# First loads of four expert stages issued in the routing stage before, with spare TensorE products beside the last scatters

## The chip, the cores and the metric

The kernel runs on one core of a Trainium2 chip. The metric is the device time of one execution in microseconds. Engines: PE (TensorE), DVE (VectorE), ACT (ScalarE), POOL (GpSimd) and SP (SyncE, which here only issues DMAs and waits).

## What is computed

Tokens `x` (16 sequences of 512, width 128, so 8192 tokens) pass six layers, each with a residual:

```python
x = x + 0.5 * _L0_ffn_ref(_layernorm(x), ...)   # to_a, a: 8 experts, top 2, capacity 2458
x = x + _L0_attn_ref(_layernorm(x), ...)        # att: causal attention
x = x + 0.5 * _L0_ffn_ref(_layernorm(x), ...)   # (routing inside att), b
x = x + 0.5 * _L1_ffn_ref(x, ...)               # to_c, c: 8 experts, top 2, own layernorm
x = x + _L1_attn_ref(_layernorm(x), ...)        # ssm: convolutions and a state-space scan
x = x + 0.5 * _L1_ffn_ref(x, ...)               # (routing inside ssm), d

# an expert layer, for each token and its two experts:
h  = gelu(row @ W1[e] + b1[e])                  # 128 -> 512
ye = h @ W2[e] + b2[e]                          # 512 -> 128
out = sum over the two experts of ye * gate
```

All arithmetic is in float32, apart from a few 0/1 tables in bfloat16.

## The kernel before

The program is a chain of stages (class `Stage`): load, to_a, a, att, b, to_c, c, ssm, d, end. Each stage writes its program for every engine and ends at a barrier of all engines (L162 and L165 in the waits), behind which its semaphores are cleared and its memory is given to the next stage.

**Routing** (class `Router`) is part of four stages: to_a and to_c (`route_stage`), att (`attention_stage`) and ssm (`scan_stage`). For each group of 128-token tiles, DVE finds the two experts of each token and a row for it in the DRAM tensor `xslots`, and POOL scatters the rows there (`pool_one`, L473: one indirect DMA for each tile and choice; 16 of them in the last group of to_a and to_c, 8 in the last group of att and ssm). After the last group DVE works out the tables (`dve_tables`): `pad_row` (L513; where the rows of each expert end), and from it `block_row` (L542; the first row of each of 71 blocks of 256 or 128 rows) and `owner` (L545; the expert of each block).

SP closes the stage (`sp_pads`): it waits for `pad_row` (L559), reads eight numbers of it (L561, `value_load`, a read from SBUF into a register of SP), writes eight pads of empty rows behind the experts' rows (L565, 131 KB each), and waits until the scatters (`sp_landed`) and the pads (L568) have landed. With `first` set (to_a and att) the landing of the scatters is waited for ahead of the pads, otherwise (to_c and ssm) behind them.

**An expert stage** (`blocks_stage`: a, b, c, d) runs over the 71 blocks with a ring of four buffers (`RING`). For each block SP reads two numbers (L891, L892) and issues three loads: the rows `xs` (L896, 131 KB), the expert's weights `W` (L899, 514 KB: 128 partitions of `PACK` = 1028 numbers) and the bias `b2` (L900, 64 KB). The first four blocks are loaded at once, later ones as buffers come free. PE flips the rows (L930), DVE copies them to `xT` (L977, or L975 with gamma and beta in c and d), PE multiplies with W1 (L939), ACT takes the gelu (L961; its first act in the stage is a table load), PE multiplies with W2 (L948), DVE adds bias and gate (L996, L999), and POOL scatters the results (L918). On PE the second product of a block stands behind the flip of the next block. `W`, `b2` and `xs` are tiles of the stage.

In the scan (`scan_stage`) L1804 (POOL) writes `HC`, which PE sums, and ACT, PE and POOL use `pre`; both are tiles of that stage. `keep_busy` (L1447) issues products whose result nobody reads.

The order of the work is the order in which each engine's program is written, with semaphores between them; nothing is planned by a scheduler.

Of the kernel before, what the change touches and what calls it, by code (L numbers as in the profile page):

```python
# [19 lines left out]
P = 128  # L20
# [169 lines left out]

class Norm:
# [60 lines left out]
class Router:  # L252
# [4 lines left out]
    def __init__(self, st, k, first, psT, psL, psP, sizes=None, ring=False):  # L257
# [8 lines left out]
        self.zeroed, self.tabled, self.counted = st.sem("r_zeroed"), st.sem("r_tabled"), st.sem("r_counted")  # L266
# [209 lines left out]
    def dve_tables(self, nc, dve, chain, st):  # L476
# [68 lines left out]
        nc.vector.tensor_copy(k.owner[:, :], owner_f[:, :])  # L545
# [23 lines left out]

# [55 lines left out]
def route_stage(nc, k, name, source, first, x=None, here=(), blank=(), w=None):  # L625
# [3 lines left out]
    with Stage(nc, name) as st:  # L629
# [80 lines left out]
        def _(pe):  # L710
# [5 lines left out]
            for s in range(last + 1):  # L716
                if G and s + 2 <= last:
                    G.pe(nc, pe, s + 2, s % 2, (s + 2) // 2, psG)
                if s < last:
                    R.pe_1a(nc, pe, s + 1, s + 1)  # L720
                R.pe_2(nc, pe, s, s)
                if s < last:
                    R.pe_1b(nc, pe, s + 1, s + 1)

        @block.gpsimd
        def _(pool):
            R.pool_start(pool)
            for s in range(last + 1):
                R.pool(pool, s, s)

        @block.sync
        def _(sp):
# [15 lines left out]
            R.sp_pads(nc, sp, empty[:, :], cleared)  # L748
# [98 lines left out]
def blocks_stage(nc, k, name, pack, down_bias, gelu, target, affine=False):  # L847
# [3 lines left out]
    with Stage(nc, name) as st:  # L851
        sem, sb, pb = st.sem, st.sb, st.pb
        w_ready = [sem(f"w_ready{i}") for i in range(RING)]
        x_ready = [sem(f"x_ready{i}") for i in range(RING)]
# [3 lines left out]
        W = sb("W", [P, RING, PACK])  # L858
        b2 = sb("b2", [P, RING, 1, D])
        xs = sb("xs", [P, RING, SPREAD, ROW])  # L860
# [28 lines left out]
        def _(sp):  # L889
            def load(j, q, waits):  # L890
                r = sp.value_load(k.block_row[0:1, bass.ds(j, 1)], min_val=0, max_val=DUMP)  # L891
                e = sp.value_load(k.owner[0:1, bass.ds(j, 1)], min_val=0, max_val=EXPERTS - 1)  # L892
                if waits:
                    sp.wait_ge(x_flipped, j - RING + 1)
                    sp.wait_ge(g_ready, j - RING + 1)
                sp.dma_start(xs[:, q, 0:parts(j), :], k.xslots[bass.ds(r, rows(j)), :].rearrange("(p s) d -> p s d", p=P)).then_inc(x_ready[q], 16)  # L896
                if waits:
                    sp.wait_ge(y_ready, j - RING + 1)
                sp.dma_start(W[:, q, :], pack[bass.ds(e, 1), :, :].rearrange("a p n -> (a p) n")).then_inc(w_ready[q], 16)  # L899
                sp.dma_start(b2[:, q, 0, :], down_bias[bass.ds(e, 1), :].to_broadcast([P, D])).then_inc(w_ready[q], 16)  # L900

            for q in range(RING):
                load(q, q, False)
            with sp.Fori(1, TURNS) as t:
                for q in range(RING):
                    load(t * RING + q, q, True)
            for j in range(BIGS, NBLK):
                load(j, j % RING, True)
# [99 lines left out]
def attention_stage(nc, k, wqkv, source):  # L1008


    with Stage(nc, "att") as st:
# [32 lines left out]
        def _(sp):  # L1044
# [3 lines left out]
            R.sp_pads(nc, sp, empty[:, :], cleared)  # L1048

        @block.gpsimd  # L1050
        def _(pool):
            R.pool_start(pool)
            for g in range(len(pairs)):
                R.pool(pool, g, g % 2)

        @block.tensor
        def _(pe):
# [125 lines left out]
            places(g)  # L1183

# [191 lines left out]
def scan_stage(nc, k, source):  # L1376
# [4 lines left out]
    with Stage(nc, "ssm") as st:  # L1381
# [4 lines left out]
        pre = sb("pre", [P, 2 * DT, SEQ])  # L1386
# [5 lines left out]
        dA, H, HC = (sb(n, [P, r, DT, SEQ]) for n, r in (("dA", RA), ("H", RH), ("HC", RP)))  # L1392
# [28 lines left out]
        def _(sp):  # L1421
# [17 lines left out]
            R.sp_pads(nc, sp, empty, cleared)  # L1439
# [3 lines left out]
        def _(pe):  # L1443
# [182 lines left out]
            R.pe_2(nc, pe, LAST, 1)  # L1626

# [150 lines left out]
        def _(pool):  # L1778
# [39 lines left out]
            R.pool(pool, LAST, 1)  # L1818
# [111 lines left out]
def macaron_kernel(nc, x, consts, l0_pack, l1_pack, l0_b2, l1_b2, wqkv, l0_bg, l0_wg, l1_wg, gamma, beta, w_in, taps, w_x, w_dt, w_out, col, conv_gates, out):  # L1930
    k = Core()
    with ExitStack() as ctx:
# [22 lines left out]
        k.col, k.gates, k.A = sb("col", [P, DT, 4 + STATES]), sb("gates", [P, 2]), sb("A", [P, DT, STATES])  # L1955
        k.bc_rows = nc.dram_tensor("bc_rows", [2, 2 * STATES, SEQ], F32, kind="Internal").ap()
# [5 lines left out]
        route_stage(nc, k, "to_a", None, True, x, here, (back["a"], back["b"]),  # L1962
                    {"in": w_in, "taps": taps, "x": w_x, "dt": w_dt, "out": w_out, "col": col, "gates": conv_gates})
        blocks_stage(nc, k, "a", l0_pack, l0_b2, ACT.Gelu_apprx_tanh, back["a"])
        attention_stage(nc, k, wqkv, back["a"])
        blocks_stage(nc, k, "b", l0_pack, l0_b2, ACT.Gelu_apprx_tanh, back["b"])
        route_stage(nc, k, "to_c", back["b"], False)
        blocks_stage(nc, k, "c", l1_pack, l1_b2, ACT.Gelu, back["c"], affine=True)
        scan_stage(nc, k, back["c"])
        blocks_stage(nc, k, "d", l1_pack, l1_b2, ACT.Gelu, back["d"], affine=True)  # L1970
# [53 lines left out]
```

## Time and profile before

| | us |
|---|---|
| median of 3 runs | 3206.42 (3205.97 to 3215.06) |
| profiled execution, its own time | 3207.38 |
| its span | 3205.5 |

| engine | busy us | share | instructions |
|---|---|---|---|
| PE | 2442.0 | 76% | 12596 |
| DVE | 2044.4 | 64% | 5988 |
| ACT | 1553.6 | 48% | 3085 |
| POOL | 1747.6 | 55% | 1361 |

The shares are means over stages that differ much. The expert stages begin at about 232, 896, 1411 and 2884 us of the span and take some 270 us each; the scan takes most of the time between 1700 and 2880 us. The table load of ACT at L961 is the first instruction behind a barrier that opens an expert stage. A granted clock of 1.00 is TensorE at 2.4 GHz, 0.50 at 1.2 GHz.

### The profile page before, as it was taken

The numbers are of one execution on the slowest core, as the hardware profiler recorded it, in microseconds if no ns is written. First come the engines' busy times: TensorE is split into PE (matmuls) and PEld (weight loads), VectorE is DVE, ScalarE is ACT, GpSimd is POOL, SyncE is SP. The second block draws the span as 40 slices with busy tenths as digits, with TensorE's granted clock in tenths as the row PEclk, the third lists the DMA queues.
The fourth block names the chain that finished last, engine by engine and source line by source line (L and its number), as shares of the span: only waits on it lengthen the run. The fifth ranks groups of instructions, "written<-read, shape, count | busy, mean of one in ns | idle before, by whom it ended". The sixth has DMA issues, their size and how long they took to land. (4 is left out here: it accounts for less than half of the span.)

```text
span 3205.5 us, 47558 instructions
## 1 busy us (share of the span) xinstructions
PE 2442.0 (76%) x12596; PEld 1708.8 (53%) x12596; DVE 2044.4 (64%) x5988; ACT 1553.6 (48%) x3085; POOL 1747.6 (55%) x1361
## 2 busy tenths in 40 slices
PE   3219996766379975439997988889888889769993
PEld 3308984655368863338883333334333334338883
DVE  4334445654444444334443999999999999974445
ACT  2205553654235544315544667666666666524552
POOL 4654441244535435644442667777777777764442
PEclk9999998988589987569998999999999999989997
DMA  9127774110167752147772444343344443327777
GB/s 305 57 67 221 215 216 126 44 54 30 36 193 220 217 170 93 56 121 221 213 216 88 140 142 147 131 136 134 134 140 146 135 134 136 131 60 222 221 215 243
DMA packets 265952, 474.58 MB, mean 148 GB/s; under 512 B 36292, under 2 KB 179480, under 8 KB 265681
## 3 DMA queue, kind: packets, MB, share of 16 engines
q1 hardware_dynamic: 223552, 400.63, 41.4%
q0 software_dynamic: 33664, 67.98, 6.0%
q10 hardware_dynamic: 8592, 4.33, 0.4%
q8 instruction: 58, 0.95, 0.1%
q14 instruction: 86, 0.70, 0.1%
HBM read 378.44 MB, written 96.18 MB: 148 GB/s over the span
## 5 line engine op out<-in xcount | busy, mean ns | idle before, releaser
L1804 POOL TENSOR_TENSOR ssm_HC<-ssm_H,ssm_BC 128x1024 f32<-128x1024 f32 x255 | 600.0, 2353 | 263.2 <-DVE ssm_psX L1870 126.6
L1539 PE MATMUL ssm_psY<-ssm_HC,ident 128*128 128x512 f32 x1020 | 506.6, 620 | 107.9 <-POOL ssm_HC L1804 106.0
L1699 ACT ACTIVATE ssm_dA<-ssm_delta,A 128x511 f32<-128x511 f32 x512 | 332.9, 710 | 153.1 <-DVE ssm_H L1879 132.1
L1539 PEld LDWEIGHTS ssm_psY<-ssm_HC,ident 128*128 128x128 f32 x1020 | 185.5, 192 | 373.7 <-issue 188.2
L1877 DVE TENSOR_TENSOR_SCAN ssm_H<-ssm_dA,ssm_psX 128x512 f32<-128x512 f32 x256 | 309.2, 1208 | 0.0
L1879 DVE TENSOR_TENSOR_SCAN ssm_H<-ssm_dA,ssm_psX 128x512 f32<-128x512 f32 x256 | 304.6, 1190 | 0.0
L473 POOL DMA_INDIRECT xslots<-att_r_xn,att_r_idx x128 | 128.4, 1003 | 243.8 <-DVE att_r_idx L453 205.6
L918 POOL DMA_INDIRECT a_back<-a_yr,a_to_row x135 | 131.1, 971 | 160.0 <-DVE a_yr L999 122.4
L918 POOL DMA_INDIRECT b_back<-b_yr,b_to_row x135 | 131.1, 971 | 158.3 <-DVE b_yr L999 121.7
L918 POOL DMA_INDIRECT c_back<-c_yr,c_to_row x135 | 131.1, 971 | 153.3 <-DVE c_yr L999 120.6
L918 POOL DMA_INDIRECT d_back<-d_yr,d_to_row x135 | 131.1, 971 | 151.0 <-DVE d_yr L999 117.2
L961 ACT ACTIVATE c_H<-c_psH,c_W 128x256 f32<-128x256 f32 (+1 forms) x284 | 116.8, 463 | 140.8 <-PE c_psH L939 135.0
L961 ACT ACTIVATE a_H<-a_psH,a_W 128x256 f32<-128x256 f32 (+1 forms) x284 | 116.5, 463 | 140.7 <-PE a_psH L939 134.4
L473 POOL DMA_INDIRECT xslots<-to_c_r_xn,to_c_r_idx x128 | 127.0, 992 | 105.9 <-issue 39.1
L961 ACT ACTIVATE b_H<-b_psH,b_W 128x256 f32<-128x256 f32 (+1 forms) x284 | 116.2, 463 | 138.5 <-PE b_psH L939 131.2
L961 ACT ACTIVATE d_H<-d_psH,d_W 128x256 f32<-128x256 f32 (+1 forms) x284 | 116.1, 463 | 138.4 <-PE d_psH L939 131.1
L473 POOL DMA_INDIRECT xslots<-to_a_r_xn,to_a_r_idx x128 | 127.3, 995 | 93.9 <-DVE to_a_r_idx L453 54.3
L1870 DVE TENSOR_TENSOR ssm_psX<-ssm_ux,ssm_BC 128x512 f32<-128x512 f32 x256 | 175.9, 687 | 0.0
L1865 DVE TENSOR_TENSOR ssm_psX<-ssm_ux,ssm_BC 128x512 f32<-128x512 f32 x256 | 173.3, 677 | 0.6
L1475 PE MATMUL ssm_psA<-ssm_hT,Wtap 128*128 128x512 f32 x360 | 166.3, 605 | 6.5 <-ACT ssm_hT L1633 6.3
L473 POOL DMA_INDIRECT xslots<-ssm_r_xn,ssm_r_idx x128 | 130.6, 1020 | 35.6 <-issue 21.7
L948 PE MATMUL a_psY<-a_W,a_H 128*128 128x128 f32 x1080 | 136.2, 277 | 6.6 <-issue 3.3
(608 smaller groups left out, 5805.3 us busy)
## 6 DMA issues: line engine op xcount, KB each, us to landing
ssm_BC<-bc_rows SPq DMA_DIRECT2D x128, 1024.0 KB
a_W<-in_l_pack SPq DMA_DIRECT2D x71, 514.0 KB
b_W<-in_l_pack SPq DMA_DIRECT2D x71, 514.0 KB
c_W<-in_l_pack SPq DMA_DIRECT2D x71, 514.0 KB
d_W<-in_l_pack SPq DMA_DIRECT2D x71, 514.0 KB
a_xs<-xslots SPq DMA_DIRECT2D x64, 131.0 KB
b_xs<-xslots SPq DMA_DIRECT2D x64, 131.0 KB
c_xs<-xslots SPq DMA_DIRECT2D x64, 131.0 KB
```

The lines of the kernel that those rows point to most:

```text
L473: pool.indirect_dma_start(out=self.k.xslots[:, :], out_offset=bass.IndirectOffsetOnAxis(ap=self.ids(s, b)[:, i:i + 1].bitcast(U32), axis=0 ...
L918: pool.indirect_dma_start(out=target[:, :], out_offset=bass.IndirectOffsetOnAxis(ap=to_row[:, q, s:s + 1].bitcast(U32), axis=0), in_=yr[:, ...
L948: last = nc.tensor.matmul(psY[:, b, s * D:(s + 1) * D], H[:, b, f, s * P:(s + 1) * P], W[:, q, HIDDEN + f * D:HIDDEN + (f + 1) * D], start ...
L961: nc.scalar.activation(H[:, b, f, 0:rows(j)], psH[:, f, 0:rows(j)], gelu, bias=W[:, q, HIDDEN + FT * D + f:HIDDEN + FT * D + f + 1]).then_ ...
L1475: last = nc.tensor.matmul(out, Wtap[:, c, t, dt * P:(dt + 1) * P], hT[:, PAD - back:PAD - back + SEQ], start=(t == 0), stop=(t == TAPS - 1))
L1539: last = nc.tensor.matmul(psY[:, dt, :], k.ident[:, :], HC[:, n % RP, dt, :], start=(n == 0), stop=(n == NB - 1))
L1699: last = nc.scalar.activation(dA[:, n % RA, dt, 1:], delta[:, b, dt, 1:], ACT.Exp, scale=A[:, dt, n:n + 1])
L1804: nc.gpsimd.tensor_tensor(HC[:, n % RP, :, :], H[:, n % RH, :, :], BC[:, n // CHUNK % SLOTS, 1, n % CHUNK:n % CHUNK + 1, :].to_broadcast([ ...
L1865: nc.vector.tensor_tensor(psX[:, 0, :], ux[:, 0, :], BC[:, c % SLOTS, 0, n % CHUNK, :], ALU.mult).then_inc(dBx_half, 1)
L1870: nc.vector.tensor_tensor(psX[:, 1, :], ux[:, 1, :], BC[:, c % SLOTS, 0, n % CHUNK, :], ALU.mult).then_inc(dBx_done, 1)
L1877: nc.vector.tensor_tensor_scan(H[:, n % RH, 0, :], dA[:, n % RA, 0, :], psX[:, 0, :], 0.0, ALU.mult, ALU.add).then_inc(h_half, 1)
L1879: nc.vector.tensor_tensor_scan(H[:, n % RH, 1, :], dA[:, n % RA, 1, :], psX[:, 1, :], 0.0, ALU.mult, ALU.add).then_inc(h_ready, 1)
```

## The change

A class `Ahead` holds the semaphores of an expert stage's loads and issues them. `W`, `b2` and `xs` become tiles of the whole program. `sp_pads` now waits, ahead of the pads, for a new semaphore `listed` (given when `owner` is written), then issues the weights and biases of the first four blocks and reads their rows' numbers; behind the wait for the pads it issues the four row loads. It doesn't wait for these loads: the expert stage does. The expert stage no longer loads its first four blocks. In the scan `HC` lies in the memory of `W`, and `pre` in that of `xs` and `b2`. POOL gives a signal (`ending`) ahead of the sixth scatter from the end, and PE then runs 10 (to_a), 13 (att) or 8 (to_c, ssm) products whose result nobody reads; those of att have 384 columns, the others 512.

```diff
+class Ahead:
+    def __init__(self, nc, k, name, pack, down_bias):
+        self.k, self.pack, self.down_bias = k, pack, down_bias
+        self.w_ready = [nc.alloc_semaphore(f"{name}_w_ready{q}") for q in range(RING)]
+        self.x_ready = [nc.alloc_semaphore(f"{name}_x_ready{q}") for q in range(RING)]
...
+    def weights(self, sp, e, q):
+        sp.dma_start(self.k.W[:, q, :], self.pack[bass.ds(e, 1), :, :].rearrange("a p n -> (a p) n")).then_inc(self.w_ready[q], 16)
+        sp.dma_start(self.k.b2[:, q, :, :], self.down_bias[bass.ds(e, 1), :].rearrange("(b a) d -> b a d", b=1).to_broadcast([P, 1, D])).then_inc(self.w_ready[q], 16)
+
+    def rows(self, sp, r, q, n):
+        sp.dma_start(self.k.xs[:, q, 0:n, :], self.k.xslots[bass.ds(r, n * P), :].rearrange("(p s) d -> p s d", p=P)).then_inc(self.x_ready[q], 16)
+
+    def owner(self, sp, j):
+        return sp.value_load(self.k.owner[0:1, bass.ds(j, 1)], min_val=0, max_val=EXPERTS - 1)
+
+    def row(self, sp, j):
+        return sp.value_load(self.k.block_row[0:1, bass.ds(j, 1)], min_val=0, max_val=DUMP)
...
-    def pool(self, pool, s, b):
+    def pool(self, pool, s, b, closing=False):
         for i in range(self.copies(s)):
+            if closing and i == self.copies(s) - 6:
+                pool.sem_inc(self.ending, 1)
             self.pool_one(pool, s, b, i)
+
+    def pe_warm(self, nc, pe, out, rhs, times):
+        pe.wait_ge(self.ending, 1)
+        for _ in range(times):
+            nc.tensor.matmul(out, self.k.ident[:, :], rhs, start=True, stop=True)
...
-        nc.vector.tensor_copy(k.owner[:, :], owner_f[:, :])
+        nc.vector.tensor_copy(k.owner[:, :], owner_f[:, :]).then_inc(self.listed, 1)
...
-    def sp_pads(self, nc, sp, empty, cleared):
+    def sp_pads(self, nc, sp, empty, cleared, ahead):
         sp.wait_ge(self.tabled, 1)
         sp.wait_ge(cleared, 1)
         at = [sp.value_load(self.k.pad_row[0:1, e:e + 1], min_val=0, max_val=DUMP - BLOCK) for e in range(EXPERTS)]
+        sp.wait_ge(self.listed, 1)
+        for q in range(RING):
+            ahead.weights(sp, ahead.owner(sp, q), q)
+        first_rows = [ahead.row(sp, q) for q in range(RING)]
         if self.first:
             self.sp_landed(sp)
         for r in at:
...
         if not self.first:
             self.sp_landed(sp)
         sp.wait_ge(self.zeroed, EXPERTS * 16)
+        for q, r in enumerate(first_rows):
+            ahead.rows(sp, r, q, SPREAD)
...
+            R.pe_warm(nc, pe, psT[:, 0:SEQ], R.xnT[:, 0:SEQ], 10 if first else 8)
...
+            R.pe_warm(nc, pe, psT[:, 0:3 * P], W[:, :, :].rearrange("p a d -> p (a d)"), 13)
...
+            R.pe_warm(nc, pe, psX[:, 0, :], Wtap[:, 0, 0:2, :].rearrange("p a c -> p (a c)"), 8)
...
-            for q in range(RING):
-                load(q, q, False)
             with sp.Fori(1, TURNS) as t:
                 for q in range(RING):
-                    load(t * RING + q, q, True)
+                    load(t * RING + q, q)
...
-        pre = sb("pre", [P, 2 * DT, SEQ])
+        pre = k.shared[:, :].rearrange("p (g t) -> p g t", g=2 * DT)
...
-        dA, H, HC = (sb(n, [P, r, DT, SEQ]) for n, r in (("dA", RA), ("H", RH), ("HC", RP)))
+        dA, H = (sb(n, [P, r, DT, SEQ]) for n, r in (("dA", RA), ("H", RH)))
+        HC = k.W[:, :, :].rearrange("p q n -> p (q n)")[:, 0:RP * DT * SEQ].rearrange("p (r a t) -> p r a t", r=RP, a=DT)
```

## Rows read from the trace of the kernel before

**Rows 1.** Windows, stage a: stretch, length, busy us by engine, clock, DMA share, GB/s.
```profile
300.00:500.00 200.00, 193.02 (x1311) 175.85 (x1310) 92.60 (x364) 101.04 (x219) 98.06 (x101) 1.00 0.76 215
```

**Rows 2.** Timeline, to_a to a: start us, length us, engine, line, operation, operands.
```profile
211.26 0.20 DVE L545 CAST owner<-to_a_r_owner_f 128x71 int32<-128x71 f32 x1
...
221.37 0.97 POOL L473 DMA_INDIRECT xslots<-to_a_r_xn,to_a_r_idx  x1 [0.30 <-issue]
223.84 4.45 SPq L565 DMA_DIRECT2D xslots<-to_a_empty  x8
232.38 1.28 ACT L961 ACT_TABLE_LOAD   x1 [16.57 <-PEq L165]
233.53 0.38 SPq L896 DMA_DIRECT2D a_xs<-xslots  x1
234.09 0.35 SPq L899 DMA_DIRECT2D a_W<-in_l_pack  x1
234.63 0.33 SPq L900 DMA_DIRECT2D a_b<-in_l_b  x1
...
235.69 0.69 PE L930 MATMUL a_psX<-ident,a_xs 128*128 128x128 f32 x2 [54.72 <-DMA a_xs<-xslots]
236.28 0.34 SPq L896 DMA_DIRECT2D a_xs<-xslots  x1
236.42 0.42 DVE L977 COPY a_xT<-a_psX 128x256 f32<-128x256 f32 x1 [19.17 <-PE a_psX L930]
...
238.22 3.62 PE L939 MATMUL a_psH<-a_xT,a_W 128*128 128x256 f32 x8 [1.83 <-DMA a_b<-in_l_b]
```

**Rows 3.** Timeline, att to b.
```profile
888.07 4.00 SPq L565 DMA_DIRECT2D xslots<-att_empty  x8
...
893.83 0.20 DVE L545 CAST owner<-att_r_owner_f 128x71 int32<-128x71 f32 x1
...
896.41 1.28 ACT L961 ACT_TABLE_LOAD   x1 [27.60 <-PEq L165]
...
902.27 3.78 PE L939 MATMUL b_psH<-b_xT,b_W 128*128 128x256 f32 x8 [1.98 <-DMA b_b<-in_l_b]
```

**Rows 4.** Timeline, to_c to c.
```profile
1387.21 4.73 SPq L565 DMA_DIRECT2D xslots<-to_c_empty  x8
...
1394.49 0.20 DVE L545 CAST owner<-to_c_r_owner_f 128x71 int32<-128x71 f32 x1
...
1406.85 0.97 POOL L473 DMA_INDIRECT xslots<-to_c_r_xn,to_c_r_idx  x1 [0.30 <-issue]
1410.81 1.28 ACT L961 ACT_TABLE_LOAD   x1 [51.88 <-PEq L165]
...
1416.54 3.78 PE L939 MATMUL c_psH<-c_xT,c_W 128*128 128x256 f32 x8 [1.68 <-DMA c_b<-in_l_b]
```

**Rows 5.** Timeline, ssm to d, with the second block's first product.
```profile
2880.44 0.20 DVE L545 CAST owner<-ssm_r_owner_f 128x71 int32<-128x71 f32 x1
...
2883.55 1.28 ACT L961 ACT_TABLE_LOAD   x1 [20.93 <-PEq L165]
...
2890.05 3.78 PE L939 MATMUL d_psH<-d_xT,d_W 128*128 128x256 f32 x8 [2.37 <-DMA d_b<-in_l_b]
...
2895.67 1.89 PE L939 MATMUL d_psH<-d_xT,d_W 128*128 128x256 f32 x8
```

**Rows 6.** Waits of SP at the end of att: us in total, times, longest.
```profile
SPq L162 <- DMA xslots<-att_empty: 3.0, 1, 3.0
```

**Rows 7.** Windows, end of ssm and opening of b; columns as in rows 1.
```profile
899.60:906.00 6.40, 4.42 (x11) 3.20 (x12) 0.98 (x5) 1.42 (x3) 0.00 (x0) 0.50 0.93 267
2866.00:2870.00 4.00, 0.00 (x0) 0.00 (x0) 3.52 (x24) 0.00 (x0) 1.88 (x2) 0.50 0.05 17
```

**Rows 8.** Timeline of PE, end of ssm: six products of 512 columns, two instructions each.
```profile
2850.42 5.40 PE L1447 MATMUL ssm_psX<-Wtap,ident 128*128 128x512 f32 x12
```

**Rows 9.** The page: busy tenths of DVE in 40 slices of the span.
```profile
DVE  4334445654444444334443999999999999974445
```

More of the change, by code:

```diff
@@ L622, with route_stage @@
 STEPS = [SEQ_TILES, SEQ_TILES] + [2 * SEQ_TILES] * (TILES // SEQ_TILES // 2 - 1)
-def route_stage(nc, k, name, source, first, x=None, here=(), blank=(), w=None):
+def route_stage(nc, k, name, source, first, ahead, x=None, here=(), blank=(), w=None):
     with Stage(nc, name) as st:
@@ L844, in _, with blocks_stage @@
             nc.vector.tensor_copy(k.ident_bf[:, :], raw[:, 2 * P:3 * P])
-def blocks_stage(nc, k, name, pack, down_bias, gelu, target, affine=False):
+def blocks_stage(nc, k, name, ahead, gelu, target, affine=False):
     with Stage(nc, name) as st:
         sem, sb, pb = st.sem, st.sb, st.pb
-        w_ready = [sem(f"w_ready{i}") for i in range(RING)]
-        x_ready = [sem(f"x_ready{i}") for i in range(RING)]
+        st.sems.extend(ahead.sems())
+        w_ready, x_ready, W, b2, xs = ahead.w_ready, ahead.x_ready, k.W, k.b2, k.xs
         stored = [sem(f"stored{i}") for i in range(RING)]
@@ L889, in _, with load @@
         def _(sp):
[L890 to L900, printed above, removed]
-            for q in range(RING):
-                load(q, q, False)
+            def load(j, q):
+                r, e = ahead.row(sp, j), ahead.owner(sp, j)
+                sp.wait_ge(x_flipped, j - RING + 1)
+                sp.wait_ge(g_ready, j - RING + 1)
+                ahead.rows(sp, r, q, parts(j))
+                sp.wait_ge(y_ready, j - RING + 1)
+                ahead.weights(sp, e, q)
             with sp.Fori(1, TURNS) as t:
                 for q in range(RING):
-                    load(t * RING + q, q, True)
+                    load(t * RING + q, q)
             for j in range(BIGS, NBLK):
-                load(j, j % RING, True)
+                load(j, j % RING)
         @block.gpsimd
@@ L1961, in macaron_kernel @@
         load_stage(nc, k, x, here, consts, l0_bg, (l0_wg, l1_wg), gamma, beta)
-        route_stage(nc, k, "to_a", None, True, x, here, (back["a"], back["b"]),
+        ahead = Ahead(nc, k, "a", l0_pack, l0_b2)
+        route_stage(nc, k, "to_a", None, True, ahead, x, here, (back["a"], back["b"]),
                     {"in": w_in, "taps": taps, "x": w_x, "dt": w_dt, "out": w_out, "col": col, "gates": conv_gates})
[L1964 to L1970, printed above, removed]
+        blocks_stage(nc, k, "a", ahead, ACT.Gelu_apprx_tanh, back["a"])
+        ahead = Ahead(nc, k, "b", l0_pack, l0_b2)
+        attention_stage(nc, k, wqkv, back["a"], ahead)
+        blocks_stage(nc, k, "b", ahead, ACT.Gelu_apprx_tanh, back["b"])
+        ahead = Ahead(nc, k, "c", l1_pack, l1_b2)
+        route_stage(nc, k, "to_c", back["b"], False, ahead)
+        blocks_stage(nc, k, "c", ahead, ACT.Gelu, back["c"], affine=True)
+        ahead = Ahead(nc, k, "d", l1_pack, l1_b2)
+        scan_stage(nc, k, back["c"], ahead)
+        blocks_stage(nc, k, "d", ahead, ACT.Gelu, back["d"], affine=True)
         end_stage(nc, k, back["d"], out)
```

27 lines of the change are left out of this document (15 added, 12 removed).

## Prediction

> **What bounds the kernel now.** I read the windows of an expert stage first. Between 300 and 500 us, in the middle of stage a, TensorE is busy 193.0 of 200 us [rows 1]. An expert stage therefore lasts as long as TensorE needs for its 71 blocks, and a block that starts earlier or later moves the whole stage by as much. The routing stages end at a barrier, and the change touches only what lies around these four barriers: the end of to_a, att, to_c and ssm, and the opening of a, b, c and d. So the timeline around each barrier comes next, engine by engine. Three marks are to be found in each: when DVE writes `owner` (L545), when the barrier opens (the table load of ACT is the first thing behind it), and when the first product with weights (L939) starts.
>
> In stage a [rows 2] the barrier opens at 232.38. SP reads two numbers and issues the first rows at 233.53, the weights at 234.09, the bias at 234.63; the rows are flipped at 235.69 and L939 starts at 238.22, 5.84 us behind the barrier. In b it is 5.86 [rows 3], in c 5.73 [rows 4], in d 6.50 [rows 5]. This is what the change can win. Ahead of the barrier the four stages differ, and that decides. In to_a `owner` is there at 211.46, long before the last scatter (issued at 221.37) has landed and the pads start at 223.84. In to_c it is there at 1394.69, and the last scatter is issued at 1406.85. In att it is there only at 894.03, when the pads had been going out since 888.07; in ssm at 2880.64, 2.9 us before the barrier opens. In these two the tables are the last or nearly the last thing of the stage.
>
> **Prices.** All from [rows 2]: a DMA issue of SP takes 0.55 us (233.53 to 234.09, 234.09 to 234.63). From the bias issue (234.63) to the next rows (236.28) lie one issue and two reads of a number, 1.65, so a read is 0.55 too. Eight pads took 4.45 us in to_a, 4.00 in att, 4.73 in to_c. Their landing was waited for 3.0 us in att [rows 6], so from there (892.07 + 3.0 = 895.07) to the open barrier (896.41) it is 1.3 us. From the first flip (235.69) over the copy (236.42 + 0.42) L939 could start after 1.2 us, with the slower affine copy of c and d an estimated 1.3; with 0.1 for the start that is 1.3 and 1.4.
>
> **The change part by part.** *Wait on `listed`, weights ahead.* SP waits for `owner`, then for each of four blocks reads one number and issues weights and bias: 4 x 1.65 = 6.6 us. Four reads of rows follow, 2.2 us. Queued behind these on SP are, in att, to_c and ssm, all eight pads, then the wait for their landing, then the four row loads (4 x 0.55 = 2.2 us), then the barrier, for which every engine waits. So the chain from `owner` to the open barrier is 6.6 + 2.2 + pads + 3.0 + 2.2 + 1.3.
>
> *Stage a.* 211.46 + 8.8 = 220.3 is before 223.84: the new work is hidden under the last scatters, with 3.5 us to spare. Only the row loads come on top: the barrier opens at 232.38 + 2.2 = 234.6, L939 starts at 235.9 in place of 238.2: -2.3 us. If scatters land later beside the weights it is up to 1 us less.
>
> *Stage b.* 894.03 + 8.8 + 4.0 + 3.0 + 2.2 + 1.3 = 913.3, L939 at 914.6 in place of 902.27: +12.4 us.
>
> *Stage c.* 1394.69 + 8.8 + 4.7 + 3.0 + 2.2 + 1.3 = 1414.7, L939 at 1416.1 in place of 1416.54: -0.4 us. Pads that were long landed here now end later than the scatters do, and that eats the gain.
>
> *Stage d.* 2880.64 + 8.8 + 4.2 + 3.0 + 2.2 + 1.3 = 2900.1 (4.2 lies between the pads of att and to_c), L939 at 2901.5 in place of 2890.05: +11.5 us.
>
> *Bytes.* Four weights and biases are 4 x (128 x 1028 + 128 x 128) x 4 = 2.37 MB. At the 267 GB/s of b's opening [rows 7] they take 8.9 us, about as long as SP needs until the first pad, but they start some 2 us behind their issue. So the pads, which go through the same SP queue, may be held by nothing or by up to 2.1 us in b, c and d each; I take 0.7 each, since most bytes are through when the pads come: +2.1.
>
> *Spare products.* They start at the sixth scatter from the end. A scatter follows the next at 0.97 + 0.30 us [rows 2], so in to_a at about 215, in to_c at 1400.5. A product of 512 columns costs 5.40 / 6 = 0.90 us at full pace [rows 8] and about twice that at half pace (first L939 of d 3.78, second 1.89 [rows 5]). The 8 to 13 products, part of them at half pace, last some 8 to 12 us and are over before SP is through, so they delay nothing; that excludes a loss. What they could gain is a first L939 at full pace: 3.78 - 1.89 = 1.9 us per stage. But between them and the opening TensorE would sit idle for about 10 us in to_a, 5 in to_c, over 20 in att and ssm. In ssm of before, six such products ended at 2855.8 [rows 8], and the granted clock of 2866 to 2870 was 0.50, the lower of the two levels, 1.2 GHz [rows 7]; it was still 0.50 at b's opening. So I take nothing, and up to 1.9 us per stage as the other end.
>
> *Moved tiles.* `HC`, `pre`, `W`, `xs` and `b2` get other addresses. The trace of before has no row for that. In the scan DVE is at 9 tenths in almost every slice [rows 9] and in the loop works on none of the moved tiles; I take nothing, with 2 us either way. The new semaphore steps of DVE and POOL are two; I take them at nothing.
>
> The sum: -2.3 + 12.4 - 0.4 + 11.5 + 2.1 = +23.3 us. Against the profiled execution (span 3205.50, its own time 3207.38) that is 3230.7; the median of the three runs is 1 us lower, so I forecast 3230 us. What is late next in all four stages is SP.
>
> **Rivals.** *Faster: the loads are hidden everywhere.* If the chain behind `owner` cost nothing, each barrier would open only 2.2 us later and L939 start 2.3, 2.3, 2.1 and 2.9 us earlier (9.6 in all); with four openings at full pace, 1.9 each, it would be -17 us: 3189. The place is SP between L561 and the pads, and it decides there: `owner` would have to come 8.8 us before the pads would otherwise go out. For it speaks to_a; against it att, where `owner` comes 6 us after the first pad [rows 3], and ssm. The Trainium skill (DMA: Bandwidth & Descriptors, Rules for kernel authors) tells authors to issue a DMA early and wait for it late so that its fixed cost overlaps; by that rule alone the time would be this rival's. I give it 0.06.
>
> *The products hold the clock.* Then the openings, late as they are, gain 1.9 us each: with c and a alone 3226, with all four 3222. For it: in c the idle time would be only some 5 us. Against it: the lower clock of ssm after such products [rows 7, 8]. 0.10, most of it for c alone.
>
> *The weights hold the pads.* If the pads of b, c and d wait the full 2.1 us, and the last scatters of to_a land 1 us later, the sum is +28.5: 3235. For it: in the openings of before the DMA engines are already at 0.93 with loads issued at the same pace [rows 7]. The Trainium skill (the same page, Queues, rings and completion order) says that descriptors of one queue are consumed in ring order on each engine; by that the pads would wait for whatever of the weights is still in the rings. 0.10.
>
> *The new work is half hidden.* If SP's reads and issues ran at half the price ahead of an otherwise quiet queue, 8.8 us would be 4.4 in b, c and d, and the sum +10: 3217, still slower. 0.04. About the same, by some mixture of these: 0.05.
>
> **How the numbers follow.** The forecast as worked out, 3230, has 0.65. Its own terms (holding 0 to 2.1 us three times, moved tiles 2 us either way, a cold opening whose length differs between stages by 1 to 2 us) make it 3224 to 3235. To leave out no more than 2 in 10 the range takes in the clock rival and the held pads: 3220 to 3236. Within 0.3% (9.6 us, about what a measurement of this kernel can tell from no change) lies 3196.8 to 3216.0. Slower: 0.65 + 0.10 + 0.10 + 0.04 and a little less for doubt, 0.87. Same 0.06, faster 0.07.
>
> **What would show it.** In the profile after, SP's first weights should be issued 0.6 us behind L545 in all four stages; the pads of att should start near 903 in place of 888, those of ssm near 2889.5, 8.8 us behind `owner` (both plus what earlier stages have moved), where those of ssm before were out ahead of it. From there to the table load of ACT it should be 10 to 12 us. From the table load to L939 it should be 1.3 to 1.5 us in place of 5.7 to 6.5. The first L939 of a, b and d should still take about 3.8 us. The prediction is wrong if the pads of att and ssm go out within 3 us of `owner`, if reads or issues of SP are well under 0.55 us, or if the scan itself changes length.

## The result, and the profile after

Measured side by side on one chip, the changed kernel takes 3233.2 us (median of 8 runs, 3230.9 to 3237.2) and the kernel before 3208.4 (8 runs, 3206.0 to 3215.1): ratio 1.0076 with a 95% interval of 1.0065 to 1.0087, 24.8 us slower. The forecast was 3230, the range 3220 to 3236. The profiled execution of the changed kernel took 3238.9 us, 31.5 more than that of before (3207.4); it is the longest of all, and by that much the sums below exceed the difference of the medians.

Line numbers have moved. L579 writes `owner` (L545 before), L211 and L214 are SP's reads of a block's weights and row number, L204 and L205 issue weights and bias, L208 the rows, L603 the pads (L565), L507 is the scatter (L473), L501 the spare products, L993 the activation whose table load marks the open barrier (L961), L971 the product with weights (L939).

The timeline of the changed kernel from to_a to a, columns as in [rows 2]:

```profile
203.99 10.40 PE L501 MATMUL to_a_psT<-to_a_r_xnT,ident 128*128 128x512 f32 x20 [23.34 <-POOLq L494]
...
211.18 0.20 DVE L579 CAST owner<-to_a_r_owner_f 128x71 int32<-128x71 f32 x1
...
212.13 0.36 SPq L204 DMA_DIRECT2D W<-in_l_pack  x1
...
220.03 0.97 POOL L507 DMA_INDIRECT xslots<-to_a_r_xn,to_a_r_idx  x1 [0.30 <-issue]
...
226.13 3.98 SPq L603 DMA_DIRECT2D xslots<-to_a_empty  x8
...
232.87 5.50 SPq L208 DMA_DIRECT2D shared<-xslots  x5
...
236.21 1.28 ACT L993 ACT_TABLE_LOAD   x1 [20.47 <-PEq L165]
...
237.35 3.75 PE L971 MATMUL a_psH<-a_xT,W 128*128 128x256 f32 x8 [0.61 <-DVE a_xT L1009]
```

From the table load to L971 it is now 1.14 us, where it was 5.84 [rows 2]: the loads of the first block are no longer waited for. But the last scatter is issued at 220.03 (ends 221.00) and the first pad comes only at 226.13, 5.1 us later, where it came 1.5 us later [rows 2]. The same timeline from att to b, to_c to c, and ssm to d:

```profile
892.72 0.20 DVE L579 CAST owner<-att_r_owner_f 128x71 int32<-128x71 f32 x1
...
901.82 4.02 SPq L603 DMA_DIRECT2D xslots<-att_empty  x8
...
910.04 5.56 SPq L208 DMA_DIRECT2D shared<-xslots  x5
...
913.44 1.28 ACT L993 ACT_TABLE_LOAD   x1 [46.46 <-PEq L165]
...
914.60 3.75 PE L971 MATMUL b_psH<-b_xT,W 128*128 128x256 f32 x8 [0.61 <-DVE b_xT L1009]
...
1405.49 0.20 DVE L579 CAST owner<-to_c_r_owner_f 128x71 int32<-128x71 f32 x1
...
1416.49 5.75 SPq L603 DMA_DIRECT2D xslots<-to_c_empty  x8
...
1417.87 0.97 POOL L507 DMA_INDIRECT xslots<-to_c_r_xn,to_c_r_idx  x1 [0.30 <-issue]
...
1426.30 5.54 SPq L208 DMA_DIRECT2D shared<-xslots  x5
...
1429.56 1.28 ACT L993 ACT_TABLE_LOAD   x1 [57.91 <-PEq L165]
...
1430.84 3.75 PE L971 MATMUL c_psH<-c_xT,W 128*128 128x256 f32 x8 [0.73 <-DVE c_xT L1007]
...
2898.15 0.20 DVE L579 CAST owner<-ssm_r_owner_f 128x71 int32<-128x71 f32 x1
...
2907.89 4.00 SPq L603 DMA_DIRECT2D xslots<-ssm_dA  x8
...
2915.53 5.83 SPq L208 DMA_DIRECT2D shared<-xslots  x5
...
2919.10 1.28 ACT L993 ACT_TABLE_LOAD   x1 [38.77 <-PEq L165]
...
2920.36 3.75 PE L971 MATMUL d_psH<-d_xT,W 128*128 128x256 f32 x8 [0.73 <-DVE d_xT L1007]
```

In att the pads went out 6.0 us ahead of the end of `owner`'s writing [rows 3]; now they come 8.9 us behind it (892.92 to 901.82), in ssm 9.5 us behind (2898.35 to 2907.89). Everything that followed the pads follows them still, so the barrier moves along. SP's own waits in the changed kernel (total us, times, longest):

```profile
SPq L211 <- DVE owner L579: 30.8, 4, 8.7
SPq L603 <- DMA xslots<-to_a_r_xn,to_a_r_idx: 5.2, 1, 5.2
SPq L606 <- DMA xslots<-to_c_empty: 3.9, 1, 3.9
SPq L208 <- DMA xslots<-att_empty: 3.7, 1, 3.7
SPq L606 <- DMA xslots<-ssm_dA: 3.4, 1, 3.4
SPq L208 <- DMA xslots<-to_a_empty: 2.6, 1, 2.6
```

The first is the new wait on `listed`, once a stage, with the pads queued behind it. The landing of the pads is now waited for 2.6 to 3.9 us (3.0 in att before [rows 6]).

The account of the profiled executions, in us, from two starts to the first product with weights: from the start of `owner`'s writing, and from the issue of the last scatter (in before at 884.62 for att, 2877.63 for ssm).

| | a | b | c | d | sum of changes |
|---|---|---|---|---|---|
| from `owner`, before | 26.96 | 8.44 | 22.05 | 9.61 | |
| from `owner`, after | 26.17 | 21.88 | 25.35 | 22.21 | +28.5 |
| from the last scatter, before | 16.85 | 17.65 | 9.69 | 12.42 | |
| from the last scatter, after | 17.32 | 32.24 | 12.97 | 25.03 | +31.0 |

By the last scatter 31.0 of the profiled difference of 31.5 lie around the barriers, by `owner` 28.5. The two sums differ because `owner` itself moves against the scatters from one execution to the next. Of what the sum by `owner` leaves over, the largest piece is the stretch from c's first product to `owner` of ssm, which holds the scan: 1467.3 us in this execution, 1463.9 before.

The first eight products take 3.75 us in all four stages, half pace, and the next block's take 1.89. The windows of the changed kernel at the end of to_a and the opening of b (columns as in [rows 1]) show why the spare products did not help:

```profile
230.00:236.00 6.00, 0.00 (x0) 0.00 (x0) 0.00 (x0) 0.00 (x0) 0.00 (x0) 0.50 0.48 132
...
914.00:916.00 2.00, 1.40 (x3) 1.18 (x4) 0.98 (x5) 0.90 (x2) 0.00 (x0) 0.50 0.06 12
```

TensorE had nothing to do for over 20 us behind the spare products of to_a (203.99 + 10.40 = 214.4, next work near 236), and the granted clock is at its lower level, 0.50.

### The profile page after: what moved, and what is told of

Same layout as the page of the kernel before. It is cut to its first block and busy times, and to the rows that moved or that the text cites. A ratio compares the mean times of both kernels' runs of the same rounds, so it can differ in the third digit from the quotient of the medians.

```text
span 3237.0 us, 47722 instructions
## 1 busy us (share of the span) xinstructions
PE 2489.5 (77%) x12674; PEld 1732.7 (54%) x12674; DVE 2045.3 (63%) x5988; ACT 1554.5 (48%) x3085; POOL 1749.5 (54%) x1361
## 5 line engine op out<-in xcount | busy, mean ns | idle before, releaser
L1839 POOL TENSOR_TENSOR W<-ssm_H,ssm_BC 128x1024 f32<-128x1024 f32 x255 | 600.7, 2356 | 267.5 <-DVE ssm_psX L1905 123.9
L1573 PE MATMUL ssm_psY<-W,ident 128*128 128x512 f32 x1020 | 506.4, 620 | 112.6 <-POOL W L1839 112.0
L1573 PEld LDWEIGHTS ssm_psY<-W,ident 128*128 128x128 f32 x1020 | 185.5, 192 | 376.5 <-POOL W L1839 193.0
L507 POOL DMA_INDIRECT xslots<-att_r_xn,att_r_idx x128 | 128.7, 1005 | 242.8 <-DVE att_r_idx L479 111.3
L507 POOL DMA_INDIRECT xslots<-to_c_r_xn,to_c_r_idx x128 | 127.4, 995 | 103.5 <-DVE to_c_r_idx L479 61.8
L993 ACT ACTIVATE c_H<-c_psH,W 128x256 f32<-128x256 f32 (+1 forms) x284 | 116.7, 464 | 136.3 <-PE c_psH L971 129.3
L993 ACT ACTIVATE a_H<-a_psH,W 128x256 f32<-128x256 f32 (+1 forms) x284 | 116.2, 464 | 136.2 <-PE a_psH L971 126.1
L993 ACT ACTIVATE d_H<-d_psH,W 128x256 f32<-128x256 f32 (+1 forms) x284 | 116.8, 464 | 134.2 <-PE d_psH L971 121.1
L993 ACT ACTIVATE b_H<-b_psH,W 128x256 f32<-128x256 f32 (+1 forms) x284 | 116.6, 464 | 134.2 <-PE b_psH L971 123.0
L507 POOL DMA_INDIRECT xslots<-to_a_r_xn,to_a_r_idx x128 | 126.6, 989 | 93.3 <-DVE to_a_r_idx L479 53.8
L507 POOL DMA_INDIRECT xslots<-ssm_r_xn,ssm_r_idx x128 | 130.9, 1023 | 35.5 <-issue 21.8
```

Of the source, the lines that this page charges most:

```text
L507: pool.indirect_dma_start(out=self.k.xslots[:, :], out_offset=bass.IndirectOffsetOnAxis(ap=self.ids(s, b)[:, i:i + 1].bitcast(U32), axis=0 ...
L993: nc.scalar.activation(H[:, b, f, 0:rows(j)], psH[:, f, 0:rows(j)], gelu, bias=W[:, q, HIDDEN + FT * D + f:HIDDEN + FT * D + f + 1]).then_ ...
L1573: last = nc.tensor.matmul(psY[:, dt, :], k.ident[:, :], HC[:, n % RP, dt, :], start=(n == 0), stop=(n == NB - 1))
L1839: nc.gpsimd.tensor_tensor(HC[:, n % RP, :, :], H[:, n % RH, :, :], BC[:, n // CHUNK % SLOTS, 1, n % CHUNK:n % CHUNK + 1, :].to_broadcast([ ...
```

## The experiments

The kernels were run in groups, each group on one chip and beside runs of the kernel before there: the changed kernel, then e1 to e4, e5 to e7, and e8 with e6 again. The medians of before differ from group to group (3208, 3202, 3166, 3163 us), so each time is set against before in its own group. The rows of before all come from one trace of the first group; where rows of a later group are set against them, a difference between the groups can be in it. The ratio is not the quotient of the two medians: for e1 it is 1.0052, some 17 us, where the medians differ by 13.5.

| | change of the median, us | ratio | 95% interval |
|---|---|---|---|
| changed kernel | +24.8 | 1.0076 | 1.0065 to 1.0087 |
| e1 pads ahead of the weights | +13.5 | 1.0052 | 1.0033 to 1.0071 |
| e2 no spare products | +26.3 | 1.0081 | 1.0064 to 1.0098 |
| e3 tiles moved, nothing else | -0.3 | 0.9997 | 0.9986 to 1.0009 |
| e4 one block ahead, pads first | -10.9 | 0.9966 | 0.9951 to 0.9980 |
| e5 narrow weights | +23.7 | 1.0082 | 1.0066 to 1.0098 |
| e6 as e4, long products | -14.8 | 0.9960 | 0.9946 to 0.9974 |
| e7 two blocks ahead, old order | +7.0 | 1.0030 | 1.0020 to 1.0040 |
| e8 as e6, two ahead in to_a and to_c | -14.2 | 0.9959 | 0.9944 to 0.9974 |
| e6 again | -10.6 | 0.9965 | 0.9951 to 0.9979 |

My theory: the loss is SP's 8.8 us of reads and issues, standing between `owner` and the pads. Rivals: the bytes of the weights hold the pads, the moved tiles slow something elsewhere, the products cost time.

**e1, the order alone.** In att, to_c and ssm the pads go out ahead of the wait on `listed`, as before; to_a stays as changed.

```diff
+        def weights():
+            sp.wait_ge(self.listed, 1)
+            for q in range(RING):
+                ahead.weights(sp, ahead.owner(sp, q), q)
+            return [ahead.row(sp, q) for q in range(RING)]
...
+        early = self.first and self.whole
+        if early:
+            first_rows = weights()
...
         for r in at:
             sp.dma_start(...empty).then_inc(self.zeroed, 16)
+        if not early:
+            first_rows = weights()
```

> The changed kernel with one order turned round: in att, to_c and ssm SP writes the pads first and issues the four weights behind them; to_a is left as changed. Theory 1 (the price is the place of the 8.8 us of SP's reads and issues ahead of the pads): the pads and their landing go out of the chain behind owner, so L939 of b comes 5.4 us later than in the kernel before (13.4 in the changed kernel), of d 4.3 us later (12.6), of c 2.1 us earlier (3.3 later); with a 0.8 earlier the time is some 7 us over the kernel before, 18 below the changed one. Rival (the price is the 2.37 MB that the DMA engines have to move before the barrier, wherever they stand in the queue): b and d stay 10 us or more late, the time 20 us or more over the kernel before.

Measured +13.5 (by the interval 10.6 to 22.7): the order alone is part of the loss, not all of it. By rows, from the last scatter to the first product, e1 loses 8.8 us over the four stages where the changed kernel loses 31.0; from `owner` it is 12.7 where the changed kernel loses 28.5. From the last scatter to the first product it is 21.76 us in b (+4.1 against before) and 17.27 in d (+4.9), close to what was expected. In b that depends on the start that is counted from: `owner` came 4.1 us behind the last scatter here and 9.2 before, so from `owner` b is 9.3 us longer. Both stages are still later than before, as the reads and issues stand ahead of the barrier even with the pads gone: in d they wait for `owner` (2879.37, first weights 2880.11), in b, where `owner` was there at 888.49, for the pads to go out (887.04 to 891.03, first weights 891.87). It missed in c: +0.2 where -2.1 was expected. The waits of e1 show it:

```profile
SPq L208 <- DMA xslots<-to_c_r_xn,to_c_r_idx: 6.7, 1, 6.7
```

The rows of c wait for the scatters themselves: the last scatter was issued at 1408.15, and the first row load left at 1413.51, 5.4 us later, beside the weights' loads. That is the hold seen in to_a of the changed kernel.

**e2, without the spare products.**

```diff
-            R.pe_warm(nc, pe, psT[:, 0:SEQ], R.xnT[:, 0:SEQ], 10 if first else 8)
...
-            R.pe_warm(nc, pe, psT[:, 0:3 * P], W[:, :, :].rearrange("p a d -> p (a d)"), 13)
...
-            R.pe_warm(nc, pe, psX[:, 0, :], Wtap[:, 0, 0:2, :].rearrange("p a c -> p (a c)"), 8)
```

> The changed kernel without the spare products. Theory 1 (they are over some 20 us before each expert stage opens, so they neither help nor cost): the time of the changed kernel, 24.8 us over the kernel before, within 3 us; first L939 of each expert stage 3.75 us as with them. Rival (they do hold the clock for some of the stage, or cost something while they run): first L939 longer than 3.75 us and the time 2 us or more higher, or the time 3 us or more lower.

+26.3, the same as the changed kernel's +24.8 within the intervals. The first products take 3.75 us here too. The timeline of e2 at the opening of b:

```profile
922.52 3.75 PE L970 MATMUL b_psH<-b_xT,W 128*128 128x256 f32 x8 [0.61 <-DVE b_xT L1008]
```

So the products cost nothing and bring nothing as they stand.

**e3, the moved tiles alone.** The kernel before with `W`, `b2`, `xs` as tiles of the program, `HC` in `W`, `pre` in the shared memory.

```diff
-        W = sb("W", [P, RING, PACK])
-        b2 = sb("b2", [P, RING, 1, D])
-        xs = sb("xs", [P, RING, SPREAD, ROW])
+        W, b2, xs = k.W, k.b2, k.xs
...
-        pre = sb("pre", [P, 2 * DT, SEQ])
+        pre = k.shared[:, :].rearrange("p (g t) -> p g t", g=2 * DT)
...
-        dA, H, HC = (sb(n, [P, r, DT, SEQ]) for n, r in (("dA", RA), ("H", RH), ("HC", RP)))
+        dA, H = (sb(n, [P, r, DT, SEQ]) for n, r in (("dA", RA), ("H", RH)))
+        HC = k.W[:, :, :].rearrange("p q n -> p (q n)")[:, 0:RP * DT * SEQ].rearrange("p (r a t) -> p r a t", r=RP, a=DT)
```

> The kernel before with nothing changed but the place of the tiles: W, xs and b2 belong to the whole program, HC lies in W and pre in the memory of xs and b2. Theory 1 (addresses cost nothing): the time of the kernel before within 3 us, the stretch from L939 of c to owner in ssm 1463.9 us as before. Rival (the longer scan in the profile of the changed kernel, 1467.3 us, comes from the moved tiles): 3 us or more over the kernel before, all of it in the scan.

-0.3 us, interval 0.9986 to 1.0009. From c's first product to `owner` of ssm it is 1461.0 us (1413.95 to 2874.97), in before 1463.9 (1416.54 to 2880.44). The moved tiles cost nothing that can be measured; that rival falls, and the 1467.3 of the changed kernel's profile is not theirs (e2, with the same tiles, has 1462.3).

**e4, one block ahead.** The order of e1, one block in place of four, the other three loaded by the expert stage at its opening, no spare products.

```diff
-            for q in range(RING):
+            for q in range(1):
                 ahead.weights(sp, ahead.owner(sp, q), q)
-            return [ahead.row(sp, q) for q in range(RING)]
+            return [ahead.row(sp, q) for q in range(1)]
...
-            def load(j, q):
+            def load(j, q, waits=True):
...
+            for q in range(1, RING):
+                load(q, q, False)
```

> Only the first block is loaded ahead (one weight, one bias, one row block), behind the pads except in to_a; the other three are loaded when the expert stage opens; no spare products. Theory 1: the chain behind owner is one read and two issues (1.65), one read (0.55), one issue (0.55) and the barrier (1.3). L939 comes earlier than in the kernel before by 3.7 us in a, 2.1 in b, 3.4 in c and 3.2 in d: some 12 us below the kernel before, 3196. Rival (what is given back at the opening is lost again because the second block's loads, issued 1 to 2 us after the barrier, come too late for the second block): L939 of the second block no earlier than in the kernel before, the time within 3 us of the kernel before.

-10.9, faster than before and near the -12 expected. From the last scatter to the first product it is 13.65, 16.51, 5.99 and 9.78 us, less than before by 3.2, 1.1, 3.7 and 2.6, together 10.7. Loading ahead the one block that the first product needs turns the loss into a gain; the other three had put their reads and issues into SP's way.

**e5, the bytes.** The weights loaded ahead have 128 of 1028 columns, so the issues stay and the bytes shrink. The first four blocks of each expert stage then compute with old values in the other columns; e5 leaves out the rest of their weights.

```diff
-    def weights(self, sp, e, q):
-        sp.dma_start(self.k.W[:, q, :], self.pack[bass.ds(e, 1), :, :]...
+    def weights(self, sp, e, q, n=PACK):
+        sp.dma_start(self.k.W[:, q, 0:n], self.pack[bass.ds(e, 1), :, 0:n]...
...
-            ahead.weights(sp, ahead.owner(sp, q), q)
+            ahead.weights(sp, ahead.owner(sp, q), q, 128)
...
+            nc.vector.memset(k.W[:, :, :], 0.0)
```

> The changed kernel, but the four weights loaded ahead bring only the first 128 of 1028 columns (0.52 MB in place of 2.37 MB with the biases); the first four blocks of each expert stage compute with old values in the other columns. SP reads and issues as often as in the changed kernel. Theory 1 (the price in b and d is SP's 8.8 us ahead of the pads; the bytes only hold what follows them): from owner to the first pad 8.8 us in b and d as before, the waits for the landed pads back to 3.0 us, in to_a the pads start 1.5 us behind the last scatter's issue in place of 5, in to_c 1 to 3 us less; in all 5 to 8 us below the changed kernel, some 18 us over the kernel before. Rival (the bytes are the price): 15 us or more below the changed kernel, within 10 us of the kernel before.

+23.7: the loss stays, so it is not the bytes. `owner` to pads in att is still 8.9 us (864.67 to 873.57). What the bytes did do is seen at the end of to_a, in the timeline of e5:

```profile
219.56 0.97 POOL L507 DMA_INDIRECT xslots<-to_a_r_xn,to_a_r_idx  x1 [0.30 <-issue]
...
222.66 3.98 SPq L603 DMA_DIRECT2D xslots<-to_a_empty  x8
```

The first pad is 2.1 us behind the end of the last scatter's issue, against 5.1 with the full weights. The first product of a comes 14.58 us behind the last scatter, 2.3 less than before: the size forecast for a, once the scatters are free. In b and d the pads' landing is waited for 3.0 and 2.8 us in place of 3.7 and 3.4. In c `owner` to pads is 10.6 us (1371.37 to 1381.98) and the landing 3.8, as with the full weights (10.8 and 3.9). The longer reads and issues of c and its longer landing are not the weights' bytes. The pads go out in 3.9 us, not 5.75; but in e2, with the full weights, they took 4.09, so the bytes do not explain that either. In e2 and e5 the pads began when the last scatter's issue was ending, in the changed kernel 1.4 us ahead of its start.

**e6, long products.** e4 with enough spare products to last until the barrier. The lines show the number of products against the changed kernel.

```diff
-            R.pe_warm(nc, pe, psT[:, 0:SEQ], R.xnT[:, 0:SEQ], 10 if first else 8)
+            R.pe_warm(nc, pe, psT[:, 0:SEQ], R.xnT[:, 0:SEQ], 29 if first else 20)
...
-            R.pe_warm(nc, pe, psT[:, 0:3 * P], W[:, :, :].rearrange("p a d -> p (a d)"), 13)
+            R.pe_warm(nc, pe, psT[:, 0:3 * P], W[:, :, :].rearrange("p a d -> p (a d)"), 26)
...
-            R.pe_warm(nc, pe, psX[:, 0, :], Wtap[:, 0, 0:2, :].rearrange("p a c -> p (a c)"), 8)
+            R.pe_warm(nc, pe, psX[:, 0, :], Wtap[:, 0, 0:2, :].rearrange("p a c -> p (a c)"), 16)
```

> The kernel with one block loaded ahead, and the spare products back, but so many of them (29, 26, 20, 16 in to_a, att, to_c, ssm) that by the pace of the changed kernel they end about 1 us before the expert stages open. Theory 1 (the products had no use because TensorE sat idle for some 20 us behind them): the openings run at full pace, first L939 1.9 us in place of 3.3 to 3.6, four stages 6 us in all below the kernel with one block ahead: some 17 us below the kernel before, 0.53%. Rival (TensorE's clock is lower at the opening all the same, or the products end behind SP and hold the barrier): the first L939 stays over 3.3 us, the time that of the kernel with one block ahead (10.9 us below the kernel before) or higher.

-14.8; -17 was expected, and the interval reaches there. The timeline of e6 at the opening of a:

```profile
231.95 1.96 PE L982 MATMUL a_psH<-a_xT,W 128*128 128x256 f32 x8 [0.61 <-DVE a_xT L1020]
...
235.24 0.44 PE L973 MATMUL a_psX<-ident,shared 128*128 128x128 f32 x2 [1.33 <-DMA shared<-xslots]
...
237.31 1.89 PE L982 MATMUL a_psH<-a_xT,W 128*128 128x256 f32 x8
...
241.04 1.89 PE L982 MATMUL a_psH<-a_xT,W 128*128 128x256 f32 x8
```

The first block runs at full pace, 1.96 in place of 3.75, with TensorE at work until 229.75; c (1.97) and d (1.97) do so too, b does not (3.75), where the products ended 5.5 us before the flip. But the second block starts 5.36 us behind the first, while the third follows the second by 3.73: TensorE waits for the second block's rows, which the expert stage loads only at its opening. Part of the gain is given back there.

**e7, two blocks in the old order.**

```diff
-        for q in range(RING):
+        for q in range(2):
             ahead.weights(sp, ahead.owner(sp, q), q)
-        first_rows = [ahead.row(sp, q) for q in range(RING)]
+        first_rows = [ahead.row(sp, q) for q in range(2)]
...
+            for q in range(2, RING):
+                load(q, q, False)
```

> The changed kernel (weights ahead of the pads, spare products) with two blocks loaded ahead in place of four; the other two are loaded when the expert stage opens. Theory 1: each block not loaded ahead takes one read, two issues, one read and one row issue (2.7 us) out of the chain behind owner in b, c and d: from owner to the first pad 4.4 us in place of 8.9, and 1.1 less between landing and barrier; b and d 5.4 us earlier each, c some 5, a about 2: 17 us below the changed kernel, some 8 us over the kernel before. Rival (a fixed price of the wait and the order, whatever the number of blocks): within 5 us of the changed kernel, 20 us over the kernel before.

+7.0, about as expected. `owner` to pads in att is 4.6 us (868.35 to 872.95) with two blocks and 8.9 with four; counted from the last scatter, d is 7.0 us longer than before with two, 12.6 with four. In b and d the loss goes with the number of reads and issues, 2.2 to 2.8 us a block. In a something else is gained besides: with two blocks the first pad comes 1.5 us behind the end of the last scatter's issue (220.43 to 221.91), as in the kernel before, where with four it is 5.1.

**e8, the second block.** e6 with two blocks ahead in to_a and to_c, where `owner` comes long before the last scatter, one in att and ssm; 32 products in att. It tests e6's reading, and is the version to which all of this points.

```diff
-        self.k, self.pack, self.down_bias = k, pack, down_bias
+        self.k, self.pack, self.down_bias, self.early = k, pack, down_bias, 2 if name in "ac" else 1
...
-            for q in range(1):
+            for q in range(ahead.early):
...
-            for q in range(1, RING):
+            for q in range(ahead.early, RING):
...
-            R.pe_warm(nc, pe, psT[:, 0:3 * P], W[:, :, :].rearrange("p a d -> p (a d)"), 26)
+            R.pe_warm(nc, pe, psT[:, 0:3 * P], W[:, :, :].rearrange("p a d -> p (a d)"), 32)
```

> As e6 (pads ahead of the weights, products 29/26/20/16), but two blocks ahead in to_a and to_c, where the owners are known long before the last scatter, one in att and ssm; and 32 products in att in place of 26, so that they end about 1 us before the opening. If the gain of the full-pace openings was given back because the second block's loads came late, the second block of a and c should now start 3.73 us behind the first, the full-pace spacing of the blocks behind it, in place of 5.36 and 5.83; the extra row load costs 0.55 ahead of each of the two barriers. b should open at full pace with its first eight products in 1.96 us in place of 3.75. Against e6 that is -1.1 in a, -1.5 in c, -1.8 in b: about -4.4 us, so about -19 against the kernel before if e6 was -14.8. Rival: the spacing is set by something else than the loads (the flips, the copies, the clock), and the second block stays over 5 us behind the first; then the whole is no faster than e6.

> The kernel of e6 once more, beside e8 on one chip: -12 to -17 us against the kernel before, the second block of a and c 5.4 to 5.8 us behind the first.

The timeline of e8 at the openings of a and b:

```profile
232.81 1.96 PE L982 MATMUL a_psH<-a_xT,W 128*128 128x256 f32 x8 [0.61 <-DVE a_xT L1020]
...
236.62 1.89 PE L982 MATMUL a_psH<-a_xT,W 128*128 128x256 f32 x8
...
871.89 1.96 PE L982 MATMUL b_psH<-b_xT,W 128*128 128x256 f32 x8 [0.61 <-DVE b_xT L1020]
...
876.30 1.99 PE L982 MATMUL b_psH<-b_xT,W 128*128 128x256 f32 x8 [0.27 <-DMA shared<-in_l_b]
```

The second block of a comes 3.81 us behind the first, that of c 3.80 (1373.63 to 1377.43), the full pace; where only one block is ahead it is 4.41 (b, which waits for a bias) and 4.69 (d). So the loads made e6's second block late, and the rival falls. All four stages open at full pace (1.96, 1.96, 1.96, 1.97). From the last scatter to the second block's first product, e8 is 18.9 us shorter than before over the four stages, e6's first run 13.9. The time is -14.2 against -10.6 for e6 beside it: 3.7 us apart where 4.4 was expected, but the intervals overlap, so the times alone don't separate the two. Some 5 us of the 18.9 were not found in the time; where they go was not settled.

In the second run of e6 the opening of d was at half pace (3.54) and that of a in between (2.60), with the same products as in the first. In d of both e8 and this run the products end 2.5 us before the first product with weights, and one opens at full pace (granted clock 1.00 over the first eight products), the other doesn't (0.55). What decides there stays open.

## Why the prediction was right, and where it was not

**What bounds, and SP as what is late next: right.** The loss is SP's work between `owner` and the pads. e1 changes the order and wins back part, e7 halves the work and wins back more than half (1.0030 against 1.0076), 3.6 us of it in a by scatters that are no longer held, e5 leaves the issues, cuts the bytes, and keeps the loss (1.0082). The other suspects are out: tiles e3, products e2.

**b and d: right in size.** b was forecast at +12.4, with 0.7 for held pads. Measured: 8.9 us from `owner` to the first pad, 4.0 of pads, 4.2 to the first row load, 3.4 from there to the table load; +13.4 from `owner`. d was +11.5 and 0.7; measured 9.5, 4.0, 3.6, 3.6, and +12.6.

**a: the mis-sized term.** -2.3 was forecast with "up to 1 us less" if scatters land later beside the weights. The first pad came 5.1 us behind the end of the last scatter's issue, not 1.5 us [rows 2]: 3.6 us more. a's change is -0.8 from `owner`, +0.5 from the last scatter. e5 shows the cause, the weights' bytes: with narrow weights the lag is 2.1 and a gains the forecast 2.3. With the full weights of one or two blocks (e4, e7, e8) it is 1.5. The new work was hidden from SP's own time, as said, but not from the landing of another engine's transfers. The same step was missed once more in the expectation of e1 for c. The Trainium skill (DMA: Bandwidth & Descriptors, Queues, rings and completion order) says that a DMA's semaphore increment lands only behind every earlier write of that DMA engine, across its queues. The trace shows another cause of the 5.1 us: the scatters' own data were late. Their last data packet ends at 225.47 and its semaphore step at 225.48, among the packets of the weights, which end at 225.31; before, both end at 223.26. In e4, e7 and e8 the weights' packets were through by 216.0, 217.9 and 216.6, ahead of the last scatter's issue. The windows of the changed kernel and, below it, of the kernel before (columns as in [rows 1]) show how full the DMA engines were:

```profile
220.00:224.00 4.00, 0.00 (x0) 0.00 (x0) 0.00 (x0) 0.00 (x0) 0.97 (x1) 0.50 0.86 246
...
220.00:224.00 4.00, 0.00 (x0) 0.00 (x0) 0.00 (x0) 0.00 (x0) 1.94 (x2) 1.00 0.15 50
```

So DMA engines full of the weights held the scatters, 0.86 busy in place of 0.15; the prediction had thought of a hold for the pads in SP's own queue and priced this one at 1 us at most.

**c: the other one.** -0.4, with 0.7 for held pads, was forecast; it is +3.3 from `owner`. `owner` to pads took 10.8 us in place of 8.8 (1405.69 to 1416.49), the pads 5.75 in place of 4.73, the landing 3.9 in place of 3.0: 3.9 us in all, 3.2 beyond what was allowed for held pads. e5 keeps 10.6 of the 10.8 us and the landing of 3.8, so the bytes are not the reason there; its pads take 3.9, but those of e2, with all the bytes, take 4.09. Only in c do scatters go out during all of this, and most of the prices came from rows without that company [rows 2, 3]. From the first weights to the last bias SP takes 6.4 us in c and 5.8 in a, where scatters go out too, 5.4 in b and 5.7 in d, where they don't. That the scatters slow SP fits these rows; it was not tried.

**Held pads.** 0 to 2.1 us, 0.7 taken. The landing waits in b and d are 3.7 and 3.4 us, in e2 with the same weights 3.2 and 3.3, in e5 3.0 and 2.8; that puts it at 0.2 to 0.7. In b the weights' first packet starts 1.0 us behind its issue (893.66 to 894.63), where some 2 us were taken, and the pads' first packet 2.1 us behind theirs (901.82 to 903.94), 0.9 in e5.

**Products and clock.** Forecast as nothing, and nothing it was (e2). The reason held in kind: idle TensorE, granted clock 0.50, 3.75 us. Their start was wrong: 215 was forecast for to_a and 1400.5 for to_c, six scatters before the end; it was 203.99 and, with the last scatter of to_c now 11.0 us later, 1401.13. The idle time was longer than thought.

**The sum.** a and c together cost some 4.5 us more than forecast, so the profiled execution stands at +28.5 by the rows from `owner` where +23.3 was forecast. The medians differ by 24.8. So the nearness of the forecast to the median is in part luck: what was missed in a and c is in the rows, and the other executions were shorter than the profiled one; where is not known, as it alone was traced. Its scan stretch was 3.4 us longer than before, which the prediction had named as a sign of being wrong; e3 shows that it is not the tiles.

**The rivals.** Hidden loads: false as the change is written, because `owner` is late in att and ssm. The Trainium skill's advice (the same page, Rules for kernel authors) to issue early and wait late did not pay here where the issues stood on the path to the barrier: the changed kernel is 24.8 us slower by following it, e4 and e8 are 10.9 and 14.2 us faster by following it for the first one or two blocks, behind the pads except in to_a. Held pads: real, at most a third of its price; the other half of that rival, scatters of to_a that land up to 1 us later, came out at 3.6. The half-hidden rival: false; a read and an issue cost 0.55 us each there too.

## What to carry to other kernels

An early load is bought with its issuing queue's time: count the reads and issues (here 2.2 us a block) and see which instructions stand behind them on that queue and who waits for those. Load ahead only what the first consumer needs, behind whatever the barrier waits for, and let the rest follow once the consumer runs, or where slack is plain. Cover of issue time is not cover of bytes: a load hidden from its own queue can still hold back the landing of another engine's transfers.

## What the runs showed of the hardware that was not expected

- A semaphore step in POOL's program runs ahead of its scatters. In to_a the signal stands ahead of the sixth scatter from the end (issued at 213.57), and TensorE, which waited for nothing else (23.34 us of idle time ended by POOL's sequencer, L494), started at 203.99, before the twelfth from the end (204.14); in to_c before the thirteenth. Here such a signal did not time the products against the scatters.
- Full weights of four blocks on SP's queue put off the landing of POOL's last scatter: 5.1 us from the end of its issue to the first pad, 2.1 with an eighth of the columns, 1.5 without them and also with one or two blocks, whose packets were through before that scatter was issued. What is late are the scatters' data packets themselves (225.47 against 223.26).
- Spare products that ended 1.2 to 1.8 us ahead of the barrier gave full pace at all four openings of e8; ended 1.5 us ahead of it, in d of e6's second run, they gave half pace all the same, and ended 5.5 us before the flip, in b of e6's first run, too.
